# Row maxima first on SyncE's queue, a later reciprocal, and queries and keys loaded by halves of a head

## The chip, the cores and the metric

One of the cores of a Trainium2 chip runs the whole program. The metric is the device time of one execution in microseconds (us), the median of three runs.

## What is computed

The reference has two layers. The first normalises x by groups, runs three attention blocks over the 3x3 patches of the image, and ends in a convolution; the second makes a convolution's weights from the patches themselves. Nearly all of the time, and all of the change, lies in the three attention blocks:

```python
for wr, br, wqkv, we, be in (three sets of weights):
    cols = unfold(t)                               # (4, 288, 4096): 3x3 patches
    cols_n = layernorm_cols(cols, ln_g, ln_b)
    cols = emha(cols_n, wr, br, wqkv, we, be) + cols
    t = fold(cols)                                 # overlapping patches are added up

def emha(x, wr, br, wqkv, we, be):                 # 8 heads of 18, 4096 tokens in 4 spans of 1024
    xr = jnp.einsum('bdn,ed->ben', x, wr) + br[None, :, None]
    q, k, v = jnp.split(xr.transpose(0, 2, 1) @ wqkv.T, 3, axis=-1)
    ...                                            # to (b, heads, spans, 1024, 18)
    attn = softmax(einsum('bhsnd,bhsmd->bhsnm', q, k) * SCALE)
    o = einsum('bhsnm,bhsmd->bhsnd', attn, v)
    ...
    return jnp.einsum('ben,fe->bfn', o, we) + be[None, :, None]
```

Each head attends within a span only: 1024 by 1024 scores, four times a head.

## The kernel before

Three layers of four images make 12 units, each of 8 heads: 96 steps, one head n a step, in a software pipeline. A step has four quarters s (one span each) of eight tiles i of 128 tokens, each tile in two halves of 512 columns; q = 8 s + i counts the tiles. Two steps, an even one (par = 0) and an odd one (par = 1), make one turn r of the hardware loop. `steps` lays them out: steps 0 to 9 project ahead only (`pre`), steps 10 to 85 also fold (`pre` and `post`), steps 86 to 95 fold without projecting. The projection runs ten chunks ahead of the attention (LEAD), the fold behind it.

What each engine does in step n:

- PE (TensorE): per tile and half `p1` (L725, scores of head n+1 with its keys, into `two`, only for the row maxima), `p2` (L733, transposed scores of head n with the maxima as three further rows, into `score`), and `pv` (L744, weighted sums and denominators, into `wsum`). Between them stand `turn_c` (the transpose of the maxima, at i = 3 of quarters 0 and 2), the projection `qkv` (L689, from tile q = 9 on, where it waits for w_in, the projection weights wc of this step), and in even steps the four parts of the `fold` (L716, at tiles 1, 3, 5, 7 of quarter 0). PE works in order. It waits for c_stored ahead of quarters 0 and 2, and for qk_in (the loaded queries and keys of head n+1) ahead of each quarter.
- DVE (VectorE): `row_max` (L1133) of every `two` tile of head n+1; `split_c` and `take_c` (L1157) make the negative maxima into three bf16 rows cT, for the second half of head n in quarter 0 and for the first half of head n+1 in quarter 2; in even steps `invert_den` (L1163), the reciprocal of the denominators of the last head pair, at h = 9 (the tenth half tile) of quarter 1; and the projection's scaling and residues (L1121, L1127).
- ACT (ScalarE): the exponentials (L942), and `take_o`, which empties `wsum` into On.
- POOL (GpSimd): the values' copies (L1301), the multiplication of the fold's input by the reciprocals (L1317), bf16 parts (L300, L302).
- SP (SyncE): every DMA of the kernel is issued here, in program order, on one queue. An issue that waits holds all that follow it.

Queries and keys go through DRAM (qkp) as three bf16 parts. `load_qk(n, par, s)` loads quarter s of head n by six DMAs: three query blocks (of 3, 2 and 1 copies of a part, L428 to L430) and three key blocks (L431 to L433), 432 KB together. The tiles Q6 and K6 (Q and K in the trace) have two buffers; the load of head n+2 goes into the buffer that head n leaves, so quarter s waits until `p2` of head n has done that quarter, and is issued when PE begins the next one. The loads of the last quarter are issued as the next step begins. `store_c` (L439) copies cT into the rows of Q6 that hold the maxima, three DMAs of 4 KB. `store_o` (L450) writes On into o_pad, `load_den` (L462) reads a head pair's denominators back from it once all of them have landed, `store_rden` (L470) writes the reciprocals. `load_weights` (wc and cq, L405 and L406) and `load_image` (T3c, L394) open a step on SP, after the last issues of the step before (`store_part`, L413); in odd steps `load_fold` and `load_we` follow (L482 to L495).

Within the quarters of a step SP's order was: load_qk of that quarter for head n+2; store_c(n, par, 1) in quarter 0; store_o; in even steps load_den in quarter 0, store_rden in quarter 1; store_c(n+1, 1-par, 0) in quarter 2; store_part.

Of the kernel before, what the change touches and what calls it, by code (L numbers as in the profile page):

```python
# [23 lines left out]
HEADS = 8  # L24
DH = E // HEADS
SPLIT = 4
# [7 lines left out]
KT = SPAN // P  # L34
# [65 lines left out]
def preact_block(nc, LAYERS, B, x, ln_g, ln_b, wr, br, wqkv, we, conv_w, conv_b,  # L100
# [8 lines left out]
    with ExitStack() as ctx:  # L109
# [8 lines left out]
        def csem(name):  # L118
            counted.append(sem(name))
            return counted[-1]  # L120
# [116 lines left out]
        part_stored = [csem(f"part_stored{i}") for i in range(3)]  # L237
        vt_ready = csem("vt_ready")
        vt_used = csem("vt_used")
        qk_in = [[csem(f"qk_in{par}_{s}") for s in range(SPLIT)] for par in range(2)]  # L240
        p1_ready = csem("p1_ready")
        max_done = csem("max_done")
        c_step = csem("c_step")
# [89 lines left out]
        def _(sp):  # L333
# [83 lines left out]

            def load_qk(n, par, s):

                sp.wait_ge(p2_ready, START + 64 * n + 16 * s - 112)  # L420
                for t in range(3):
                    sp.wait_ge(part_stored[t], START + 16 * (CHUNKS * (n // HEADS) + 2 * s + 2))
                sp.nop(nofuse=True)
                tok = slice(s * SPAN, (s + 1) * SPAN)
                h = (n % HEADS) * DH
                q = qkp[(n // HEADS) % 2, :, bass.ds(h, DH), tok]
                kk = qkp[(n // HEADS) % 2, :, bass.ds(h + E, DH), tok]
                sp.dma_start(Q6[0:3 * DH, par, tok], q[0:1].to_broadcast([3, DH, SPAN])).then_inc(qk_in[par][s], 16)  # L428
                sp.dma_start(Q6[3 * DH:5 * DH, par, tok], q[1:2].to_broadcast([2, DH, SPAN])).then_inc(qk_in[par][s], 16)
                sp.dma_start(Q6[5 * DH:6 * DH, par, tok], q[2]).then_inc(qk_in[par][s], 16)  # L430
                sp.dma_start(K6[0:3 * DH, par, tok], kk[0:3]).then_inc(qk_in[par][s], 16)  # L431
                sp.dma_start(K6[3 * DH:5 * DH, par, tok], kk[0:2]).then_inc(qk_in[par][s], 16)
                sp.dma_start(K6[5 * DH:6 * DH, par, tok], kk[0]).then_inc(qk_in[par][s], 16)  # L433
# [81 lines left out]
                        store_part(g, t)  # L515
            for n in range(2):
                load_image(LEAD - 1 + n, 1 - n)
                for s in range(SPLIT):
                    load_qk(n, n, s)
                if n == 1:  # L520
                    store_c(0, 0, 0)
                for t in range(3):
                    store_part(LEAD - 2 + n, t)

            def step(n, r, par, pre, post, first=False, nxt=True, ahead=True):
                g, p = n + LEAD, r - LEAD // 2
                if pre:
                    load_weights(g)
                    load_image(g + 1, 1 - par)
                if post and par == 1:  # L530
                    load_fold(p + 1)
                    load_we(p + 1)
                for s in range(SPLIT):
                    if ahead:
                        load_qk(n + 2, par, s)
                    if s == 0:
                        store_c(n, par, 1)
                    if post and par == 0 and s == 1:
                        sp.wait_ge(post_in, START + 160 * (p + 1))
                        sp.nop(nofuse=True)  # L540
                    if s or not first:
                        store_o(n - (0 if s else 1), par if s else 1 - par, (s - 1) % SPLIT)
                    if par == 0 and s == 0 and not first:
                        load_den(r - 1)
                    if par == 0 and s == 1 and not first:
                        store_rden(r - 1)
                    if post and par == 0 and s == 1:
                        store_new(p)
                    if s == 2 and nxt:
                        store_c(n + 1, 1 - par, 0)  # L550
                    if pre and s == 2:
                        for i in range(SPLIT):
                            sp.wait_ge(qk_in[1 - par][i], START + 96 * (r + par + 1))
                        sp.nop(nofuse=True)
                        store_part(g, 0)
                    if pre and s == 3:
                        store_part(g, 1)
                        store_part(g, 2)
# [71 lines left out]
        def _(pe):  # L630
# [144 lines left out]

            def first_scores(k):

                if k % KT == 0:
                    pe.wait_ge(qk_in[0][k // KT], START + 96)
                for half in range(2):  # L780
                    p1(0, 0, k // KT, k % KT, half)

# [8 lines left out]
            def step(n, r, par, pre, post, first=False, nxt=True, ahead=True):  # L791
# [4 lines left out]
                for s in range(SPLIT):  # L796
                    if s % 2 == 0:
                        pe.wait_ge(c_stored[s // 2], START + 48 * (n + 1))
                    if nxt:
                        pe.wait_ge(qk_in[1 - par][s], START + 96 * (r + 1 + par))  # L800
                    for i in range(KT):
                        q = KT * s + i
                        for half in range(2):
                            if nxt:
                                p1(n + 1, 1 - par, s, i, half)
                            p2(n, par, s, i, half)
                            if half == 0 and i % 2 and i >= 3:
                                pv(n, s, i - 3)
                                pv(n, s, i - 2)
                            if half == 0 and i == 1 and (s or not first):  # L810
                                pv(n - (0 if s else 1), (s - 1) % SPLIT, KT - 2)
                                pv(n - (0 if s else 1), (s - 1) % SPLIT, KT - 1)
                            if half == 0 and post and par == 0 and q in fold_slots:
                                fold(p, fold_slots.index(q), 2 * g - 1 if pre else 2 * UN, p + 1)
                        if i == 3 and s == 0:
                            turn_c(n, 1)
                        if i == 3 and s == 2 and nxt:
                            turn_c(n + 1, 0)
                        if pre:
                            if 1 <= q < 5:  # L820
                                stats(g, aux[1], q - 1)
                            if q == 12:
                                spread_rstd(g, aux[1][:, :])
                            if q in qkv_slots:
                                k = qkv_slots.index(q)
                                qkv(g, par, k // 3, k % 3, folded, g - LEAD + 2)
                            if q in (27, 28):
                                turn_v(g, q - 27)
# [201 lines left out]
        def _(dve):  # L1030
# [175 lines left out]
            def step(n, r, par, pre, post, first=False, nxt=True, ahead=True):  # L1206
                g, p = n + LEAD, r - LEAD // 2
                for s in range(SPLIT):
                    for i in range(KT):
                        q = KT * s + i  # L1210
                        for half in range(2):
# [8 lines left out]
                                take_c(n, 1)  # L1220
                            if h == 7 and s == 2 and nxt:
                                take_c(n + 1, 0)
                            if h == 9 and s == 1 and par == 0 and not first:
                                invert_den(r - 1)
                            if pre and 5 <= q < 12 and 2 * (q - 5) + half < 13:
                                inverse_std(g, 2 * (q - 5) + half, aux[1])
# [211 lines left out]
```

## Time and profile before

| | |
|---|---|
| Median of three runs | 8402.65 us (8384.46 to 8405.12) |
| Profiled execution | 8427.33 us |
| Its span, first to last instruction | 8425.5 us |
| Mean granted TensorE clock | 0.957 of 2.4 GHz |
| PE busy | 7664.7 us (91%) |
| DVE busy | 4985.8 us (59%) |
| ACT busy | 4032.8 us (48%) |
| POOL busy | 1520.7 us (18%) |
| Queue of SyncE's DMAs | 492340 packets, 492.67 MB, 22.1% of 16 DMA engines |

Times are from the start of the profiled span. The prologue ends at about 431 us, the 96 steps at about 7235 us, and the rest is the last folds and the second layer. Idle time stands behind the instruction that ended it, with its releaser; only idle time of the engine that bounds a stretch costs time. A row of a stretch gives its start and end, its length, the busy time (and instructions) of PE, PEld, DVE, ACT and POOL in it, the granted clock, the mean share of the 16 DMA engines at work and what they moved in GB/s. The granted clock is given in shares of full speed; it has two levels, 1.0 and 0.5 (2.4 and 1.2 GHz).

### The profile page before, as it was taken

What the parts mean: (1) busy time and instruction counts of PE and PEld (TensorE: products, weight loads), DVE (VectorE), ACT (ScalarE), POOL (GpSimd) and SP (SyncE); (2) the same over time, 40 slices, a digit from 0 to 9 for tenths busy, and PEclk for the clock granted to TensorE, in tenths of its full rate; (3) what the DMA queues carried; (4) which work ended last, traced back from release to release, by engine and by line L of the source; (5) the groups of instructions that cost most, each with busy time, mean ns of one, the idle gap of its engine ahead of it and who ended that gap; (6) DMA issues with size and microseconds to landing.
All of it is one profiled execution on the core that took longest, in us unless ns stands there. A gap on an engine that the chain in (4) does not pass through costs nothing.

```text
span 8425.5 us, 186127 instructions
## 1 busy us (share of the span) xinstructions
PE 7664.7 (91%) x52148; PEld 3159.6 (38%) x52148; DVE 4985.8 (59%) x9805; ACT 4032.8 (48%) x7374; POOL 1520.7 (18%) x1509
## 2 busy tenths in 40 slices
PE   3899989999999999999999999999999989579999
PEld 1333333333334333333333343333333333233333
DVE  3577756666666666666676666666666666112222
ACT  0156645555555555555555555555555656200000
POOL 0211112212222222212122222222122100110000
PEclk9799989999999999999999999999999999789999
DMA  3212222222222222222222222222222211211100
GB/s 68 63 51 62 59 60 65 74 62 74 63 64 74 59 73 63 73 63 74 62 75 64 70 67 65 73 58 73 62 74 65 65 45 53 51 38 29 29 17 5
DMA packets 493064, 502.51 MB, mean 60 GB/s; under 512 B 248064, under 2 KB 374640, under 8 KB 491972
## 3 DMA queue, kind: packets, MB, share of 16 engines
q1 hardware_dynamic: 492340, 492.67, 22.1%
q8 instruction: 477, 7.82, 0.4%
q14 instruction: 247, 2.02, 0.1%
HBM read 351.86 MB, written 138.27 MB: 58 GB/s over the span
## 4 chain that ended last, share of the span: by engine, by line
PE 67%; SPq 12%; DVE 8%; DMA 6%; issue 6%; POOL 1%; ACT 1%; DVEq 0%; ACTq 0%; POOLq 0%
PE two L725 14%; PE wsum L744 14%; PE aux L689 10%; PE score L733 9%; PE score L880 8%; DVE mxs L1133 6%; PE aux L716 5%; DMA Q<-cT 3%; SPq L439 2%; SPq L450 1%; PE two L866 1%; DMA den_t<-o_pad 1%; SPq L428 1%; PE aux L664 1%; PE misc L889 1%
## 5 line engine op out<-in xcount | busy, mean ns | idle before, releaser
L1133 DVE TENSOR_REDUCE mxs<-two 128x1 f32<-128x512 f32 x6144 | 4053.9, 686 | 2027.7 <-PE two L725 2008.6
L942 ACT ACTIVATE Pt<-score 128x512 f32<-128x512 f32 x6144 | 3531.8, 598 | 2853.0 <-PE score L733 2756.8
L725 PE MATMUL two<-K,Q 108*128 108x512 bf16 x6144 | 2410.7, 393 | 413.1 <-DVE mxs L1133 239.9
L733 PE MATMUL score<-Q,K 111*128 111x512 bf16 x6144 | 2378.7, 388 | 9.8 <-ACT Pt L942 8.3
L744 PE MATMUL wsum<-Pt,Vh 128*32 128x256 f32 x24576 | 1682.2, 392 | 4.4 <-issue 4.2
L725 PEld LDWEIGHTS two<-K,Q 108*128 108x128 bf16 x6144 | 621.1, 101 | 2328.5 <-DVE mxs L1133 1811.0
L689 PE MATMUL aux<-T3c,wc 96*108 96x512 f32 x2304 | 1245.5, 629 | 20.9 <-DVE qn L1121 15.8
L744 PEld LDWEIGHTS wsum<-Pt,Vh 128*32 128x32 f32 x24576 | 650.3, 110 | 896.6 <-issue 526.2
L733 PEld LDWEIGHTS score<-Q,K 111*128 111x128 bf16 x6144 | 603.6, 98 | 514.8 <-ACT Pt L942 235.6
L1301 POOL COPY Vh<-Vall 128x144 f32 (+1 forms) x384 | 117.2, 305 | 3543.6 <-PE wsum L744 3543.3
L880 PE MATMUL score<-Vall,w2s 96*128 x1536 | 674.6, 595 | 0.0
L1261 DVE TENSOR_TENSOR Pt<-score,D 128x512 f32<-128x512 f32 x256 | 177.1, 692 | 655.4 <-PE score L880 624.1
L716 PE MATMUL aux<-OPc,wes 81*32 81x256 f32 x6912 | 443.8, 404 | 106.7 <-POOL OPc L1317 104.6
L689 PEld LDWEIGHTS aux<-T3c,wc 96*108 96x108 f32 x2304 | 421.2, 184 | 243.2 <-issue 74.4
L880 PEld LDWEIGHTS score<-Vall,w2s 96*128 96x128 f32 x1536 | 290.5, 191 | 382.2 <-issue 355.4
L300 POOL CAST parts<-resid 108x512 bf16<-108x512 f32 x258 | 158.2, 613 | 1467.5 <-DVE resid L1127 1467.5
L716 PEld LDWEIGHTS aux<-OPc,wes 81*32 81x32 f32 x6912 | 238.6, 115 | 279.2 <-issue 145.6
L1317 POOL TENSOR_TENSOR OPc<-OPc,Rb 80x2376 f32<-80x2376 f32 x48 | 250.7, 5224 | 463.8 <-DMA tq<-t_pad 463.8
L302 POOL TENSOR_TENSOR parts<-resid,parts 108x512 bf16<-108x512 f32 x258 | 298.3, 1156 | 20.9
L1121 DVE TENSOR_TENSOR qn<-aux,rstd 108x512 f32<-108x512 f32 x384 | 261.2, 682 | 68.3 <-ACT rstd L918 58.0
L1127 DVE SCALAR_TENSOR_TENSOR resid<-qn,cq,parts 108x512 f32<-108x512 f32 x288 | 231.5, 804 | 3.1 <-ACT parts L924 3.1
L924 ACT ACTIVATE parts<-qn,cq 108x512 bf16<-108x512 f32 x288 | 206.9, 722 | 46.3 <-DVE qn L1121 46.3
(122 smaller groups left out, 3347.6 us busy)
## 6 DMA issues: line engine op xcount, KB each, us to landing
qkp<-parts SPq DMA_DIRECT2D x192, 324.0 KB
wc<-wc_all SPq DMA_DIRECT2D x87, 486.0 KB
Q<-qkp SPq DMA_DIRECT2D x384, 108.0 KB
K<-qkp SPq DMA_DIRECT2D x384, 108.0 KB
OPc<-o_pad SPq DMA_DIRECT2D x48, 742.5 KB
Rb<-rden_pad SPq DMA_DIRECT2D x192, 185.6 KB
o_pad<-On SPq DMA_DIRECT2D x1536, 20.6 KB
Q<-qkp SPq DMA_DIRECT2D x384, 72.0 KB
```

Of the source, the lines that this page charges most:

```text
L302: eng.tensor_tensor(parts[:, t, 2, :], resid[:, t, :], parts[:, t, 1, :], ALU.subtract).then_inc(l_done, 1)
L689: last = mm(aux[t % 2][0:MT, :], wc[:, i * 3 * E + t * MT:i * 3 * E + (t + 1) * MT], T3c[:, par, i:i + ROWS, :].rearrange("p y x -> p (y x ...
L716: last = mm(aux[0][32 * j:32 * j + 32, 0:4 * IMG], wes[:, tap * 32:(tap + 1) * 32], OPc[:, a, y:y + 4, 2 - jj:2 - jj + IMG], start=(tap == ...
L725: mm(two[:, i, :], Q6[0:PROD, par, tile], K6[0:PROD, par, s * SPAN + i * BANK:s * SPAN + (i + 1) * BANK], start=True, stop=True).then_inc( ...
L733: mm(score[i][:, :], K6[:, par, tile], Q6[:, par, s * SPAN + i * BANK:s * SPAN + (i + 1) * BANK], start=True, stop=True).then_inc(p2_ready, 1)
L744: last = mm(wsum[32 * j:32 * j + 32, 0:QB], Vh[:, s % 2, kt, :], Pt[:, kt % 4, j * QB:(j + 1) * QB], start=(kt == 0), stop=(kt == KT - 1))
L880: last = mm(gbank[m % 2], w2s[:, i * 1024 + m * P:i * 1024 + (m + 1) * P], taps(b, c, i), start=(i == 0), stop=(i == 2))
L942: act.activation(Pt[:, kt % 4, i * BANK:(i + 1) * BANK], score[i][:, :], ACT.Exp, scale=SCALE).then_inc(exp_done, 1)
L1121: dve.tensor_tensor(qn[:, t, :], aux[t % 2][0:MT, :], rstd[0:MT, :], ALU.mult).then_inc(qn_ready, 1)
L1127: dve.scalar_tensor_tensor(out=resid[:, t, :], in0=qn[:, t, :], scalar=cq[:, t:t + 1], in1=parts[:, t, 0, :], op0=ALU.add, op1=ALU.subtrac ...
L1133: dve.tensor_reduce(mxs[:, s // 2, i, (s % 2) * 8 + q:(s % 2) * 8 + q + 1], two[:, i, :], AX_X, ALU.max).then_inc(max_done, 1)
L1317: pool.tensor_tensor(OPc[0:NR, :, :, :].rearrange("c a y x -> c (a y x)"), OPc[0:NR, :, :, :].rearrange("c a y x -> c (a y x)"), Rb[:, :, ...
```

## The change

Three things. Queries and keys are loaded by halves of a head (2048 tokens, 864 KB) in place of quarters: six DMAs twice as long, issued in quarters 1 and 3 of SP's program once `p2` of head n has done both quarters of that half; the four semaphores qk_in of a buffer become two, and PE waits for them ahead of quarters 0 and 2. On SP, store_c goes ahead of everything else in its quarter, and load_qk behind it; store_rden moves from quarter 1 to quarter 3, ahead of that quarter's load. On DVE, `invert_den` moves from quarter 1 to quarter 2 (h = 9 in both).

```diff
--- before.py
+++ after.py
@@ -237,7 +237,7 @@
         part_stored = [csem(f"part_stored{i}") for i in range(3)]
         vt_ready = csem("vt_ready")
         vt_used = csem("vt_used")
-        qk_in = [[csem(f"qk_in{par}_{s}") for s in range(SPLIT)] for par in range(2)]
+        qk_in = [[csem(f"qk_in{par}_{s}") for s in range(SPLIT // 2)] for par in range(2)]
         p1_ready = csem("p1_ready")
         max_done = csem("max_done")
         c_step = csem("c_step")
@@ -417,16 +417,16 @@
 
             def load_qk(n, par, s):
 
-                sp.wait_ge(p2_ready, START + 64 * n + 16 * s - 112)
+                sp.wait_ge(p2_ready, START + 64 * n + 32 * s - 96)
                 for t in range(3):
-                    sp.wait_ge(part_stored[t], START + 16 * (CHUNKS * (n // HEADS) + 2 * s + 2))
+                    sp.wait_ge(part_stored[t], START + 16 * (CHUNKS * (n // HEADS) + 4 * s + 4))
                 sp.nop(nofuse=True)
-                tok = slice(s * SPAN, (s + 1) * SPAN)
+                tok = slice(2 * s * SPAN, 2 * (s + 1) * SPAN)
                 h = (n % HEADS) * DH
                 q = qkp[(n // HEADS) % 2, :, bass.ds(h, DH), tok]
                 kk = qkp[(n // HEADS) % 2, :, bass.ds(h + E, DH), tok]
-                sp.dma_start(Q6[0:3 * DH, par, tok], q[0:1].to_broadcast([3, DH, SPAN])).then_inc(qk_in[par][s], 16)
-                sp.dma_start(Q6[3 * DH:5 * DH, par, tok], q[1:2].to_broadcast([2, DH, SPAN])).then_inc(qk_in[par][s], 16)
+                sp.dma_start(Q6[0:3 * DH, par, tok], q[0:1].to_broadcast([3, DH, 2 * SPAN])).then_inc(qk_in[par][s], 16)
+                sp.dma_start(Q6[3 * DH:5 * DH, par, tok], q[1:2].to_broadcast([2, DH, 2 * SPAN])).then_inc(qk_in[par][s], 16)
                 sp.dma_start(Q6[5 * DH:6 * DH, par, tok], q[2]).then_inc(qk_in[par][s], 16)
                 sp.dma_start(K6[0:3 * DH, par, tok], kk[0:3]).then_inc(qk_in[par][s], 16)
                 sp.dma_start(K6[3 * DH:5 * DH, par, tok], kk[0:2]).then_inc(qk_in[par][s], 16)
@@ -515,7 +515,7 @@
                         store_part(g, t)
             for n in range(2):
                 load_image(LEAD - 1 + n, 1 - n)
-                for s in range(SPLIT):
+                for s in range(SPLIT // 2):
                     load_qk(n, n, s)
                 if n == 1:
                     store_c(0, 0, 0)
@@ -531,10 +531,14 @@
                     load_fold(p + 1)
                     load_we(p + 1)
                 for s in range(SPLIT):
-                    if ahead:
-                        load_qk(n + 2, par, s)
                     if s == 0:
                         store_c(n, par, 1)
+                    if s == 2 and nxt:
+                        store_c(n + 1, 1 - par, 0)
+                    if par == 0 and s == 3 and not first:
+                        store_rden(r - 1)
+                    if ahead and s % 2:
+                        load_qk(n + 2, par, s // 2)
                     if post and par == 0 and s == 1:
                         sp.wait_ge(post_in, START + 160 * (p + 1))
                         sp.nop(nofuse=True)
@@ -542,14 +546,10 @@
                         store_o(n - (0 if s else 1), par if s else 1 - par, (s - 1) % SPLIT)
                     if par == 0 and s == 0 and not first:
                         load_den(r - 1)
-                    if par == 0 and s == 1 and not first:
-                        store_rden(r - 1)
                     if post and par == 0 and s == 1:
                         store_new(p)
-                    if s == 2 and nxt:
-                        store_c(n + 1, 1 - par, 0)
                     if pre and s == 2:
-                        for i in range(SPLIT):
+                        for i in range(SPLIT // 2):
                             sp.wait_ge(qk_in[1 - par][i], START + 96 * (r + par + 1))
                         sp.nop(nofuse=True)
                         store_part(g, 0)
@@ -775,8 +775,8 @@
 
             def first_scores(k):
 
-                if k % KT == 0:
-                    pe.wait_ge(qk_in[0][k // KT], START + 96)
+                if k % (2 * KT) == 0:
+                    pe.wait_ge(qk_in[0][k // (2 * KT)], START + 96)
                 for half in range(2):
                     p1(0, 0, k // KT, k % KT, half)
 
@@ -796,8 +796,8 @@
                 for s in range(SPLIT):
                     if s % 2 == 0:
                         pe.wait_ge(c_stored[s // 2], START + 48 * (n + 1))
-                    if nxt:
-                        pe.wait_ge(qk_in[1 - par][s], START + 96 * (r + 1 + par))
+                    if nxt and s % 2 == 0:
+                        pe.wait_ge(qk_in[1 - par][s // 2], START + 96 * (r + 1 + par))
                     for i in range(KT):
                         q = KT * s + i
                         for half in range(2):
@@ -1220,7 +1220,7 @@
                                 take_c(n, 1)
                             if h == 7 and s == 2 and nxt:
                                 take_c(n + 1, 0)
-                            if h == 9 and s == 1 and par == 0 and not first:
+                            if h == 9 and s == 2 and par == 0 and not first:
                                 invert_den(r - 1)
                             if pre and 5 <= q < 12 and 2 * (q - 5) + half < 13:
                                 inverse_std(g, 2 * (q - 5) + half, aux[1])
```

## Rows read from the trace of the kernel before

**Rows 1.** The page: span; busy time, share and instructions of each engine.

```profile
span 8425.5 us, 186127 instructions
...
PE 7664.7 (91%) x52148; PEld 3159.6 (38%) x52148; DVE 4985.8 (59%) x9805; ACT 4032.8 (48%) x7374; POOL 1520.7 (18%) x1509
```

**Rows 2.** Steps 9, 41, 42, 59, 11-85, half clock: length, busy PE/PEld/DVE/ACT/POOL, clock, DMA.

```profile
1032.83:1096.97 64.14, 62.43 (x444) 25.79 (x442) 47.96 (x97) 41.19 (x77) 12.73 (x15) 1.00 0.21 60
3374.68:3439.58 64.90, 62.59 (x443) 25.77 (x442) 48.09 (x97) 41.18 (x77) 18.63 (x17) 1.00 0.33 88
3439.58:3518.04 78.46, 72.80 (x587) 30.98 (x586) 48.61 (x99) 41.33 (x77) 12.73 (x15) 0.96 0.19 52
4675.01:4745.45 70.44, 65.29 (x444) 26.45 (x442) 49.64 (x97) 41.29 (x77) 18.61 (x17) 0.95 0.32 81
1210.90:6620.10 5409.20, 5104.00 (x38480) 2134.01 (x38478) 3633.90 (x7275) 3095.44 (x5701) 1179.15 (x1201) 0.97 0.25 68
3476.40:3483.20 6.80, 5.18 (x16) 1.73 (x20) 4.17 (x7) 2.40 (x4) 0.00 (x0) 0.50 0.00 0
```

**Rows 3.** PE's timeline in steps 41, 42, 59: start, us, work [idle <- releaser].

```profile
3391.80 1.02 PE L689 MATMUL aux<-T3c,wc 96*108 96x512 f32 x2
...
3464.59 0.59 PE L689 MATMUL aux<-T3c,wc 96*108 96x512 f32 x1
...
4709.78 0.61 PE L725 MATMUL two<-K,Q 108*128 108x512 bf16 x1 [3.44 <-DMA Q<-cT]
```

**Rows 4.** The waits, whole span: us in total, times, longest us.

```profile
DVE rden_t L1163 <- DMA den_t<-o_pad: 265.6, 47, 47.8
...
PE two L725 <- DMA Q<-cT: 51.8, 36, 3.4
```

**Rows 5.** DVE's timeline in step 42.

```profile
3476.86 0.55 DVE L1163 RECIPROCAL rden_t<-den_t 128x64 f32<-128x64 f32 x1 [5.13 <-DMA den_t<-o_pad]
...
3497.44 0.69 DVE L1133 TENSOR_REDUCE mxs<-two 128x1 f32<-128x512 f32 x1 [0.83 <-PE two L725]
```

**Rows 6.** SyncE's timeline of DMA issues in steps 41 and 42.

```profile
3375.03 0.85 SPq L428 DMA_DIRECT2D Q<-qkp  x1
...
3383.37 0.35 SPq L405 DMA_DIRECT2D wc<-wc_all  x1
...
3384.89 1.36 SPq L394 DMA_DIRECT2D T3c<-t_pad  x3
...
3430.59 1.84 SPq L439 DMA_DIRECT2D Q<-cT  x3
...
3462.10 0.84 SPq L428 DMA_DIRECT2D Q<-qkp  x1
...
3466.79 2.49 SPq L439 DMA_DIRECT2D Q<-cT  x3
...
3473.89 1.29 SPq L462 DMA_DIRECT2D den_t<-o_pad  x2
```

**Rows 7.** SyncE's timeline in the prologue.

```profile
383.67 0.74 SPq L428 DMA_DIRECT2D Q<-qkp  x1
...
406.86 1.86 SPq L439 DMA_DIRECT2D Q<-cT  x3
```

**Rows 8.** The c stores (tile cT) of 400 to 414 us, issue to landing.

```profile
DMA to landing us min/median/max: 2.3/2.3/3.6
```

**Rows 9.** DMA rate, 344 to 369.4 us (loads back to back), 40 slices.

```profile
GB/s 37 120 55 29 77 116 58 68 113 74 68 116 71 71 113 71 58 74 113 61 61 77 74 97 55 71 77 58 106 52 52 52 48 52 52 52 52 126 235 221
```

**Rows 10.** Two stretches of step 41, 10.3 and 12.3 us into it, as rows 2.

```profile
3385.00:3386.00 1.00, 0.87 (x5) 0.29 (x3) 0.99 (x3) 0.77 (x2) 0.00 (x0) 1.00 0.97 291
3387.00:3388.00 1.00, 1.00 (x18) 0.42 (x18) 0.78 (x4) 0.60 (x2) 0.00 (x0) 1.00 1.09 153
```

**Rows 11.** Tile T3c in step 41, issue to landing.

```profile
DMA to landing us min/median/max: 3.7/3.8/4.9
```

**Rows 12.** PE's waits in the prologue, 340 to 441 us.

```profile
PE two L725 <- DMA K<-qkp: 7.8, 1, 7.8
```

## The prediction

> **What bounds the kernel now.** I read the page first, then busy time by steps, the waits, and the timelines of PE, DVE and SyncE. PE is busy 7664.7 of 8425.5 us [rows 1], and a step in which it hardly waits lasts 64.14 us at the full granted clock: step 9 [rows 2]. That is PE's own pace. (A step runs from the first score matmul, L733, of a head to that of the next, counted from 0; "odd" is par = 1.) From step 10 on every even step also folds, in its first quarter. The first projection matmul starts 17.1 us into odd step 41 (3391.80 - 3374.68) and 25.0 us into even step 42 (3464.59 - 3439.58) [rows 2, 3]. So the fold costs 7.9 us, and a quiet even step would last 72.0 us.
>
> The 75 steps 11 to 85 take 5409.2 us [rows 2]. Quiet ones would take 38 x 64.1 + 37 x 72.0 = 5101 us, so 308 us go to stalls. Measured like the sample rows, the 38 odd steps add up to 2520.1 us (mean 66.3) and the 37 even ones to 2889.1 us (mean 78.1): an odd step loses 2.2 us on mean, an even one 6.1 us.
>
> The waits name both [rows 4]. In even steps DVE waits for the denominators (47 waits, 265.6 us; without the one of 47.8 us, which is the tail's, 4.7 us each), and PE starves behind DVE. In odd steps PE waits for the maxima's rows (DMA Q<-cT: 36 waits, 51.8 us, longest 3.4). The clock adds to both: in step 42 DVE waits 5.13 us [rows 5], and the 6.8 us that follow are granted 0.50, which is 1.2 in place of 2.4 GHz [rows 2]. Step 59, with a c wait of 3.44 us on PE [rows 3], lasts 70.44 us at 0.95 [rows 2]. It loses 6.3 us, 1.8 us for each us of wait. That factor prices every PE stall below.
>
> **Part 1: the denominators.** SyncE works in order. In step 42 it issues quarter 0 of queries and keys at 3462.10, only when PE begins its second quarter, then the c rows at 3466.79, then old output rows, and den_t at 3473.89 [rows 6]; DVE goes on at 3476.86 [rows 5], in the middle of that quarter. After the change nothing that waits for PE's second quarter stands before load_den, only the c rows, whose ct_ready comes in the first. So den_t is issued in the first quarter, and DVE asks for it a quarter later than now. Even with the load priced in part 3 ahead of it, it lands over 20 us before it is asked for: the wait goes. 37 even steps x 6.1 = -224 us. Even steps 2 to 8 and 10 are in part 3. Of the last steps 86 to 92 gain 4 x 6 = -24 us (94 is quiet already). The reciprocal itself (0.55 us) moves just behind the tenth maximum of the third quarter; there DVE idles 0.83 us [rows 5], so it costs 0; without that cover 46 x 0.55 = 25 us. store_rden moves behind store_part(g, 0) in the same even step; its reader, load_fold, is issued after the next step has begun, so 0. SyncE issues 12 load DMAs a step in place of 24; it isn't on the path: 0.
>
> **Part 2: the maxima's rows.** For the next head they are issued once DVE has them, about half into the third quarter, in place of the fourth (3430.59 in step 41 [rows 6]). For the same head's second half they no longer stand behind quarter 0. But they still stand behind the load that starts the step, and that is now a half: in an odd step the bytes ahead of them are the same (one half for two quarters). So I don't count this wait as gone by itself; bounds 0 and -83 us (38 x 2.2). It goes if PE comes later to the third quarter, which part 3 says.
>
> **Part 3: the halves.** Here the change costs. In the prologue four quarters are issued without a pause from 383.67 us on, then three c stores of 4 KB, the last at about 408.1 [rows 7]. That one lands 3.6 us later, at 411.7, against 2.3 for the others [rows 8]. So the stores wait for what was issued ahead of them, and four quarters take 411.7 - 383.7 - 2.3 = 25.8 us (the last term is a store with nothing ahead), 6.4 us each. Where nothing else moves, the loads run at 48 to 52 GB/s [rows 9], far below the 291 GB/s of other transfers with all engines full [rows 10]. They are bound by their bytes, so a half should take 6.4 us more than a quarter.
>
> The Trainium skill (DMA: Bandwidth & Descriptors, Rules for kernel authors) says why: a leading zero-stride broadcast of c copies confines a DMA to at most c of the 16 engines, and these loads lead with 3 and 2 copies. The plateau of rows 9 agrees.
>
> The load that starts each step (3375.03; quarter 3 now, half 1 then) waits for the same event in both kernels. Behind it in SyncE's order and on the DMA engines stand output rows, two parts and, issued at 3383.37, wc, the projection weights of this very step [rows 6]. T3c is queued right behind wc; its three DMAs, issued from 3384.89 to 3385.9 [rows 6], take 3.7 to 4.9 us [rows 11], so they land 13.9 to 16.1 us into the step. I put wc in the middle, 14.9 us, and PE wants it at 17.1 us in an odd step (25.0 in a folding even one): now it has 2.2 us to spare. With 6.4 us more wc lands at 20.3 to 22.5 us, and PE stands 3.2 to 5.4 us in every odd step; even steps keep 2.5 us or more. wc's last rows now move while all 16 DMA engines are full [rows 10]; later most engines are done with their share, which may give back up to 1 us. I take 3.7 us, near the lower end. What is queued behind this wait is all of PE: scores, weighted sums, projection.
>
> Price: 3.7 us x 1.7 to 1.8 for the clock = 6.3 us. 38 odd steps: 64.1 + 6.3 = 70.4 against 66.3, +156 us; the c wait is hidden then, as PE reaches the third quarter 6 us later. The early steps have no fold's transfers beside them, and I take 5.5 us: odd ones (1 to 9) 5 x 5.5 = +28 us; even ones (2 to 8) lose what the denominators give them, 0. In the prologue PE's wait of 7.8 us for the first quarter [rows 12] becomes one for a half, +6 us; the first fold (step 10) is loaded behind a half, +6 us, which eats that step's gain of 6.
>
> **Sum** against the profiled execution, 8427.3 us (its span 8425.5 [rows 1]): -224 - 24 + 156 + 28 + 6 = -58, so 8369 us. The median of the three runs is 24.7 us lower, 8402.65; I predict 8345 us.
>
> **The rivals.** A, wc isn't late: a load's time would be mostly a fixed cost, a half costing what a quarter did. Then -224 - 24 - 6 (step 10) - 20 (steps 2 to 8), and 0 to -83 for the c rows: 8403 less 274 to 357 = 8046 to 8129. Against it: a 4 KB store lands in 2.3 us and a quarter takes 6.4 [rows 7, 8]. By the Trainium skill (same page and section) small transfers should be coalesced, since under 64 KB one mostly pays overhead. By that rule the halves would gain; rows 8 and 9 speak against it here. Chance 0.2.
>
> B, slower than before: the same queue, but wc lands with T3c's last row, at 22.5 us. PE waits 5.4 us, 9.7 us a step: 38 x 7.5 (73.8 against 66.3) + 5 x 9.7 + 4 x 4.6 + 6 - 248 = +110, 8513 us. The change turns into a loss from 7.3 us a step on (47 steps x 7.3 = 343 us, against 248 - 6 and the old stalls of these steps, 83 + 20), a wait of 4.1 us. For it: wc would meet the fold's transfers, which already keep the engines full 12 us into the step [rows 10]. Against it: the late rows are few and have free engines beside them. Chance 0.2 for a wait over 4.3 us.
>
> C, the change doesn't do what it says, den_t is still late: SyncE would have to stand at the c rows into the second quarter. Then +190 us from the halves alone, 8590 us; 0.02.
>
> **How the numbers follow.** Forecast 0.58: a wait of 3.1 to 4.3 us, 8300 to 8410 us. The range 8090 to 8470 leaves out half of A (0.1), a third of B (0.07) and C. A measurement of this kernel tells about 0.3% (25 us) from no change. Faster by more: three quarters of the forecast and A, 0.63; within: 0.16; slower: B and C, 0.21.
>
> **What would show it.** Right: DVE's reciprocal never waits inside the loop; no half clock in even steps, which last 72 us; in odd steps a new PE wait of 3 to 4 us before L689, 17 us into the step, for DMA wc<-wc_all, half clock behind it, steps near 70 us and no c wait. Wrong: no wait before L689 (A); L689 starting after 21.4 us (B); a PE wait in the third quarter of even steps (the reciprocal's cover); den_t issued after the first quarter (C).

## The result and the profile after

The changed kernel takes 8424.72 us (median of 12 runs, 8415.45 to 8437.13); the kernel before, run beside it, 8402.18 us (12 runs, 8383.8 to 8422.21). The ratio is 1.0028, 95% interval 1.0018 to 1.0038: slower by 22.5 us, where 57 us less were forecast (8345). The sign is the other one, though the time lies inside the range of 8090 to 8470. The profiled execution took 8420.37 us, 4 us under the median of its kernel; that of before (8427.33) lay 25 us above the median of its own.

The page of the kernel after, span and busy time, answers [rows 1]:

```profile
span 8418.3 us, 182301 instructions
...
PE 7643.5 (91%) x52148; PEld 3157.4 (38%) x52148; DVE 4984.0 (59%) x9805; ACT 4031.2 (48%) x7374; POOL 1521.2 (18%) x1509
```

Stretches of the kernel after, columns as in [rows 2]: steps 9, 41, 42 and 59, steps 11 to 85 together, the half clock of step 41, and two stretches of 4 us at 2 and 10 us into step 41.

```profile
1065.99:1135.26 69.27, 64.33 (x443) 26.19 (x442) 48.06 (x97) 41.25 (x77) 12.72 (x15) 0.98 0.19 55
3394.11:3465.49 71.38, 65.43 (x443) 26.42 (x442) 48.05 (x97) 41.26 (x77) 18.66 (x17) 0.95 0.30 80
3465.49:3537.51 72.02, 70.32 (x588) 30.47 (x586) 48.71 (x99) 41.22 (x77) 12.73 (x15) 1.00 0.19 56
4684.83:4755.88 71.05, 65.29 (x444) 26.48 (x442) 48.06 (x97) 41.27 (x77) 18.65 (x17) 0.95 0.31 80
1245.68:6619.98 5374.30, 5074.12 (x38479) 2130.54 (x38478) 3628.36 (x7275) 3093.21 (x5701) 1179.75 (x1201) 0.98 0.25 68
...
3414.47:3421.29 6.82, 5.65 (x10) 1.92 (x10) 1.52 (x4) 1.45 (x3) 0.00 (x0) 0.50 0.75 145
...
3396.10:3400.10 4.00, 4.00 (x48) 2.22 (x40) 3.25 (x8) 2.81 (x6) 0.30 (x1) 1.00 0.28 83
3404.10:3408.10 4.00, 3.80 (x28) 1.31 (x28) 3.05 (x9) 2.34 (x5) 0.00 (x0) 1.00 0.66 193
```

The even step 42 has become quiet: 72.02 us at the full clock, against 78.46 at 0.96 in [rows 2]. The odd step 41, which was quiet at 64.90, now takes 71.38 at 0.95, and step 9, which was at PE's pace, 69.27. Added up over steps 11 to 85: the 37 even steps fell from 2889.1 to 2664.3 us (-224.8, 72.0 each), the 38 odd ones rose from 2520.1 to 2710.0 (+189.9, 71.3 each). The difference, -35, is that of the two stretches (5409.20 and 5374.30).

The waits of the kernel after, whole span, as [rows 4] (us in total, times, longest us):

```profile
POOL OPc L1317 <- DMA tq<-t_pad: 735.3, 47, 33.3
...
PE aux L689 <- DMA cq<-cq_all: 203.6, 47, 5.2
...
DVE rden_t L1163 <- DMA den_t<-o_pad: 47.8, 1, 47.8
...
ACT On L949 <- DMA o_pad<-On: 14.5, 4, 4.2
...
PE wsum L744 <- ACT On L949: 13.8, 4, 4.1
```

The two waits of [rows 4] are gone: DVE waits for den_t once, in the tail, and no wait of PE for Q<-cT stands in the list. In their place PE waits 47 times, 203.6 us, before the projection's first matmul: in the 38 odd steps of the loop 4.53 us on mean, in steps 1 to 9 3.5. The wait is put down to cq because cq is issued right behind wc on the same semaphore (w_in). It is the new PE wait before L689 that the prediction named.

PE's timeline in step 41 of the kernel after, as [rows 3]:

```profile
3415.64 2.01 PE L689 MATMUL aux<-T3c,wc 96*108 96x512 f32 x2 [4.24 <-DMA cq<-cq_all]
```

The first projection matmul starts 21.53 us into the step (3415.64 - 3394.11); in [rows 3] it was 17.1. The 6.82 us around it are granted 0.50, that is 1.2 GHz, as the row above shows: the stall costs 7.2 us (71.3 - 64.1) for 4.53 us of wait, 1.58 us for each.

SyncE's timeline in steps 41 and 42 of the kernel after, as [rows 6]:

```profile
3394.45 0.86 SPq L428 DMA_DIRECT2D Q<-qkp  x1
...
3403.69 1.75 SPq L405 DMA_DIRECT2D wc<-wc_all  x1
3405.72 0.82 SPq L406 DMA_DIRECT2D cq<-cq_all  x1
3407.02 2.60 SPq L394 DMA_DIRECT2D T3c<-t_pad  x3
...
3416.93 2.35 SPq L439 DMA_DIRECT2D Q<-cT  x3
...
3465.86 0.84 SPq L428 DMA_DIRECT2D Q<-qkp  x1
...
3488.54 1.30 SPq L462 DMA_DIRECT2D den_t<-o_pad  x2
```

wc is issued 9.6 us into the step, 0.9 later than before (8.7), and its wait ends only at 21.5. den_t is issued 23.0 us into step 42 (before: 34.3), 1.2 us behind the end of its first quarter and so a little later than forecast, but DVE asks for it at 49.9 and nobody waits. The reciprocal, in DVE's timeline of step 42, a quarter later than in [rows 5], has no idle time in front and 0.42 us two instructions on:

```profile
3515.41 0.54 DVE L1163 RECIPROCAL rden_t<-den_t 128x64 f32<-128x64 f32 x1
3515.87 0.62 DVE L1133 TENSOR_REDUCE mxs<-two 128x1 f32<-128x512 f32 x1
3516.91 0.69 DVE L1133 TENSOR_REDUCE mxs<-two 128x1 f32<-128x512 f32 x1 [0.42 <-PE two L725]
```

### The profile page after: what moved, and what is told of

Its sections match the earlier page's. It is cut to its first block, busy times and chain, and to the rows that moved or that the text cites. A ratio compares the mean times of both kernels' runs of the same rounds, so it can differ in the third digit from the quotient of the medians.

```text
span 8418.3 us, 182301 instructions
## 1 busy us (share of the span) xinstructions
PE 7643.5 (91%) x52148; PEld 3157.4 (38%) x52148; DVE 4984.0 (59%) x9805; ACT 4031.2 (48%) x7374; POOL 1521.2 (18%) x1509
## 4 chain that ended last, share of the span: by engine, by line
PE 74%; DVE 8%; DMA 8%; SPq 5%; issue 4%; POOL 1%; ACT 0%; DVEq 0%; ACTq 0%; POOLq 0%
PE wsum L744 16%; PE two L725 15%; PE aux L689 13%; PE score L733 10%; PE score L880 8%; DVE mxs L1133 6%; DMA cq<-cq_all 6%; PE aux L716 5%; PE two L866 1%; SPq L405 1%; PE misc L889 1%; SPq L450 1%; PE aux L674 1%; PE aux L701 1%; PE aux L700 1%
## 5 line engine op out<-in xcount | busy, mean ns | idle before, releaser
L1133 DVE TENSOR_REDUCE mxs<-two 128x1 f32<-128x512 f32 x6144 | 4061.8, 686 | 2239.3 <-PE two L725 2217.2
L725 PE MATMUL two<-K,Q 108*128 108x512 bf16 x6144 | 2403.6, 392 | 205.6 <-DVE mxs L1133 68.3
L744 PE MATMUL wsum<-Pt,Vh 128*32 128x256 f32 x24576 | 1654.1, 387 | 16.1 <-ACT On L949 13.8
L689 PE MATMUL aux<-T3c,wc 96*108 96x512 f32 x2304 | 1274.7, 642 | 224.4 <-DMA cq<-cq_all 203.6
L725 PEld LDWEIGHTS two<-K,Q 108*128 108x128 bf16 x6144 | 624.5, 102 | 2105.3 <-DVE mxs L1133 1645.1
L689 PEld LDWEIGHTS aux<-T3c,wc 96*108 96x108 f32 x2304 | 425.6, 188 | 456.8 <-issue 295.1
L1317 POOL TENSOR_TENSOR OPc<-OPc,Rb 80x2376 f32<-80x2376 f32 x48 | 251.1, 5230 | 735.3 <-DMA tq<-t_pad 735.3
L1121 DVE TENSOR_TENSOR qn<-aux,rstd 108x512 f32<-108x512 f32 x384 | 261.4, 683 | 72.0 <-ACT rstd L918 66.3
L664 PEld LDWEIGHTS aux<-mean_w,vsum 96*128 96x128 f32 x1376 | 203.3, 193 | 45.6 <-issue 1.1
```

Source lines behind the costliest of these rows:

```text
L689: last = mm(aux[t % 2][0:MT, :], wc[:, i * 3 * E + t * MT:i * 3 * E + (t + 1) * MT], T3c[:, par, i:i + ROWS, :].rearrange("p y x -> p (y x ...
L725: mm(two[:, i, :], Q6[0:PROD, par, tile], K6[0:PROD, par, s * SPAN + i * BANK:s * SPAN + (i + 1) * BANK], start=True, stop=True).then_inc( ...
L744: last = mm(wsum[32 * j:32 * j + 32, 0:QB], Vh[:, s % 2, kt, :], Pt[:, kt % 4, j * QB:(j + 1) * QB], start=(kt == 0), stop=(kt == KT - 1))
L1121: dve.tensor_tensor(qn[:, t, :], aux[t % 2][0:MT, :], rstd[0:MT, :], ALU.mult).then_inc(qn_ready, 1)
L1133: dve.tensor_reduce(mxs[:, s // 2, i, (s % 2) * 8 + q:(s % 2) * 8 + q + 1], two[:, i, :], AX_X, ALU.max).then_inc(max_done, 1)
L1317: pool.tensor_tensor(OPc[0:NR, :, :, :].rearrange("c a y x -> c (a y x)"), OPc[0:NR, :, :, :].rearrange("c a y x -> c (a y x)"), Rb[:, :, ...
```

## The experiments

Two theories stood. **The head-of-line theory:** the half that opens each step fills the few DMA engines to which it is confined, wc stands behind it, and PE behind wc; the moves on SyncE and DVE are good by themselves. **Its rival:** something else in the new order (the maxima's rows ahead of the load, the reciprocal in the third quarter) costs the odd steps. Times are medians; each ratio is to the kernel before on the same chip: 8397.06 us beside quarters in the new order, the halves alone, the weights ahead and one copy to a DMA; 8385.03 beside the denominators alone, the rows alone and quarters with one copy; 8389.51 beside the half further back.

**Quarters in the new order.** Against the kernel after, only the loads go back to quarters (the semaphores and the slices with them):

```diff
-                    if ahead and s % 2:
-                        load_qk(n + 2, par, s // 2)
+                    if ahead:
+                        load_qk(n + 2, par, s)
```

> The order and the reciprocal's place of the changed kernel, but loads by quarters as before. Queue theory (the projection weights wc stand behind the load that opens a step on two or three DMA engines, and a half is too long there): wc lands near 15 us into the step again, no PE wait before L689, odd steps 64.3 us, even steps 72.0 as in the changed kernel, and no c wait, since one quarter less stands ahead of the c stores. From the changed kernel's 8424.7: 38 x 7.0 + 9 x 5.8 + 20 for the last odd steps = 340 less, about 8080 us (8050 to 8110). Rival (the new order itself delays wc): odd steps stay at 71 us, 8390 to 8430.

Measured: 8062.98 us, ratio 0.9600 (0.9584 to 0.9616). Steps 41, 42 and 11 to 85 of this run:

```profile
3229.08:3293.22 64.14, 62.42 (x443) 25.79 (x442) 47.97 (x97) 41.18 (x77) 18.64 (x17) 1.00 0.33 89
3293.22:3365.23 72.01, 70.30 (x587) 30.41 (x586) 48.70 (x99) 41.22 (x77) 12.73 (x15) 1.00 0.20 57
1185.35:6290.13 5104.78, 4974.22 (x38479) 2107.43 (x38478) 3631.98 (x7275) 3089.96 (x5701) 1179.56 (x1201) 1.00 0.26 72
```

Both kinds of step run at PE's own pace and the full clock: the 75 steps take 5104.8 us, where quiet ones would take 5101. So the two moves are worth 334 us (8397 - 8063), and the halves cost 362 us (8425 - 8063): all of it, and the 22 to 28 us by which the kernel after lies above the one before (8402 beside it, 8397 here). The rival falls. With the run of one copy to a DMA below this is the fastest version.

**The halves alone.** The order on SyncE and the place of the reciprocal are those of before:

```diff
                 for s in range(SPLIT):
-                    if s == 0:
-                        store_c(n, par, 1)
-                    if s == 2 and nxt:
-                        store_c(n + 1, 1 - par, 0)
-                    if par == 0 and s == 3 and not first:
-                        store_rden(r - 1)
                     if ahead and s % 2:
                         load_qk(n + 2, par, s // 2)
+                    if s == 0:
+                        store_c(n, par, 1)
...
-                            if h == 9 and s == 2 and par == 0 and not first:
+                            if h == 9 and s == 1 and par == 0 and not first:
```

> Loads by halves with SyncE's old order and the reciprocal at its old place. Queue theory: as in the changed kernel, wc late, odd steps 71.3 us. The denominators come early without the moves, because no load stands ahead of load_den in quarter 0 any more: den_t lands near 26 us into an even step, the reciprocal asks for it at 31 us, even steps 72.0 us; 8415 to 8435 us, no difference from the changed kernel. Rival (the moves carry the even steps' gain): even steps stay near 78 us, 37 x 6 = 225 us more, 8650 us.

Measured: 8425.98 us, ratio 1.0037 (1.0022 to 1.0051). Step 41, and two waits, of this run:

```profile
3400.98:3472.28 71.30, 65.11 (x443) 26.39 (x442) 48.06 (x97) 41.28 (x77) 18.70 (x17) 0.95 0.31 80
```

```profile
PE aux L689 <- DMA cq<-cq_all: 206.3, 47, 5.7
...
DVE rden_t L1163 <- DMA den_t<-o_pad: 48.0, 1, 48.0
```

It is the kernel after, to 1.3 us. With halves no load stands in the even quarters of SyncE's program, so neither den_t nor the maxima's rows stand behind a load of their own quarter, whatever the order; the moves then add nothing. For the -224 us of the even steps part 1 gave two reasons together, no load ahead of den_t and a later reciprocal; here the first is enough by itself.

**The denominators alone, and the maxima's rows alone,** both on the kernel before, with its quarters. The first takes the reciprocal to quarter 2 and store_rden to quarter 3, the second puts both store_c ahead of the load:

```diff
-                            if h == 9 and s == 1 and par == 0 and not first:
+                            if h == 9 and s == 2 and par == 0 and not first:
```

> The kernel before with the reciprocal a quarter later and store_rden in quarter 3; loads by quarters, ahead of the c stores as before. If the even steps' loss is DVE's wait for den_t: it is asked for at 48 us and lands at 37 us, even steps 72.0 us, odd ones keep their c wait (66.3 us on mean): 8402 - 225 - 20 (steps 2 to 8) - 6 - 24 = 8127 us (8100 to 8160). Rival (another wait stands behind it in the even steps): over 8200 us.

```diff
                 for s in range(SPLIT):
-                    if ahead:
-                        load_qk(n + 2, par, s)
                     if s == 0:
                         store_c(n, par, 1)
+                    if s == 2 and nxt:
+                        store_c(n + 1, 1 - par, 0)
+                    if ahead:
+                        load_qk(n + 2, par, s)
...
-                    if s == 2 and nxt:
-                        store_c(n + 1, 1 - par, 0)
```

> The kernel before with store_c ahead of load_qk in its quarter, nothing else. If the odd steps' c wait comes from the quarter that stands ahead of the c stores: they land some 6 us earlier (near 25 us, wanted at 31.4), odd steps 64.3 us, even steps unchanged at 78: 8402 - 83 - 5 = 8315 us (8300 to 8340). Rival (the fold's transfers, not the quarter, hold them): c wait stays, 8390 to 8410 us.

Measured: the denominators alone 8108.53 us, ratio 0.9663 (0.9638 to 0.9687), even steps 72.0; the rows alone 8259.73 us, ratio 0.9848 (0.9830 to 0.9866), odd steps 64.3, even ones 76.0. The wait that each leaves, the first run's and then the second's:

```profile
PE two L725 <- DMA Q<-cT: 32.3, 32, 3.3
```

```profile
DVE rden_t L1163 <- DMA den_t<-o_pad: 215.8, 47, 48.1
```

Each removes its own wait of [rows 4] and leaves the other's; a later reciprocal, too, is enough by itself for the even steps. The second run was 40 us faster than its lowest expectation: with the rows ahead of the load the queue behind them moves up too (den_t is issued 32.4 us into step 42, 34.3 before), so the even steps gained 2 us as well (78.1 to 76.0). That counts twice when the two gains are added (277 + 125 = 402 us, together they gave 334).

**The weights ahead of the half.** Against the kernel after: the half that opens a step is issued behind the next weights of that step.

```diff
                 if pre:
                     load_weights(g)
+                if nxt and not first:
+                    load_qk(n + 1, 1 - par, 1)
+                if pre:
                     load_image(g + 1, 1 - par)
...
-                    if ahead and s % 2:
-                        load_qk(n + 2, par, s // 2)
+                    if ahead and s == 1:
+                        load_qk(n + 2, par, 0)
```

> The changed kernel with the second half's load issued behind load_weights of the next step in place of ahead of it; all else is the same. Queue theory: the wait before L689 is gone. The c stores of an odd step still stand behind the same bytes (one half, T3c, the fold's rows), land at 32 to 33 us and are wanted at 31.4: odd steps 65.5 to 67.5 us, early steps 64.2. 8425 - 38 x 4.8 - 9 x 5.8 = 8190 us (8150 to 8240). Rival (the DMA engines as a whole are too full at the start of a step, whatever the order): wc late still, over 8350 us.

Measured: 8140.45 us, ratio 0.9693 (0.9676 to 0.9709), below the expected 8150 to 8240. The wait before L689 is gone, and the early steps are quiet (64.1 us): the cost of the halves is wc's place in the queue. But odd steps still lose 2.0 us (66.2), in the third quarter, and not by the cause that was expected there (PE waiting for the maxima's rows). GpSimd's, VectorE's and PE's timelines in step 53 of this run, where L1320, L1130, L1136 and L728 are L1317, L1127, L1133 and L725 of before:

```profile
4109.60 5.22 POOL L1320 TENSOR_TENSOR OPc<-OPc,Rb 80x2376 f32<-80x2376 f32 x1 [11.39 <-DMA tq<-t_pad]
```

```profile
4111.55 3.81 DVE L1130 SCALAR_TENSOR_TENSOR resid<-qn,cq,parts 108x512 f32<-108x512 f32 x1
4115.29 0.68 DVE L1136 TENSOR_REDUCE mxs<-two 128x1 f32<-128x512 f32 x1
```

```profile
4116.03 0.61 PE L728 MATMUL two<-K,Q 108*128 108x512 bf16 x1 [2.31 <-DVE mxs L1136]
```

VectorE's residue, which takes 0.74 us elsewhere, lasts 3.81 and ends at 4115.36, 0.54 us behind the multiplication (4109.60 + 5.22 = 4114.82). The maximum behind it is late, and PE waits 2.31 us for the tile. The residue is stretched in all 38 odd steps of the loop (to 1.4 to 3.9 us), and PE waits behind it in 37. The image and the fold's loads stood behind the half, so the multiplication started near 28 us of the step; in the kernel before it started near 26, and stretched the same instruction by more than 0.3 us in 19 of 38.

**The half further back.** To test that, the fold's loads and the maxima's rows too are issued ahead of the half (against the kernel after):

```diff
                     if s == 0:
                         store_c(n, par, 1)
+                        if nxt and not first:
+                            load_qk(n + 1, 1 - par, 1)
...
-                    if ahead and s % 2:
-                        load_qk(n + 2, par, s // 2)
+                    if ahead and s == 1:
+                        load_qk(n + 2, par, 0)
```

> The kernel after, with the half that opens a step moved further back than in the run that only put the next step's weights ahead of it: now the image, in odd steps the fold's loads, and the maxima's rows of this step's second half are issued ahead of it too. In that run odd steps still lost 2.0 us (66.2 against 64.1): L1127 of VectorE (there L1130), which reads two tiles, lasted 2.4 to 3.9 us in place of 0.74 whenever it began while GpSimd's multiplication OPc (5.2 us, from about 28.1 us of the step) was running, and ended just behind it; the maxima behind it came late and PE waited. Theory 1: that is all that is left, and OPc starts late because its loads stand behind the half. With the fold's loads ahead, OPc starts near 25 us as with quarters, the projection weights and the maxima's rows are early too: odd steps 64.1 to 64.6, even ones 72.0, 8060 to 8090 us. Rival: what PE waited for at the third quarter was the half itself (its last rows, needed from 31.4 us on); it is now issued some 10 us later, so the wait would grow: odd steps over 67 us, 8180 us or more.

Measured: 8276.65 us, ratio 0.9876 (0.9847 to 0.9905): the time lies where the rival had it (8180 us or more, odd steps over 67), but not by its cause. There is no wait for the half, and the residues no longer stretch, as theory 1 had it. But the multiplication did not start at 25 us; it started at 17.5, as soon as GpSimd was free, and met another instruction of VectorE. GpSimd, VectorE and PE in step 41 of this run (L727, L1135 are L725, L1133 of before):

```profile
3328.11 5.19 POOL L1319 TENSOR_TENSOR OPc<-OPc,Rb 80x2376 f32<-80x2376 f32 x1
```

```profile
3328.30 5.03 DVE L1113 SCALAR_TENSOR_TENSOR guess<-nw,guess 128x4 f32<-128x4 f32 x1
3333.24 0.68 DVE L1135 TENSOR_REDUCE mxs<-two 128x1 f32<-128x512 f32 x1
...
3335.18 0.15 DVE L1113 SCALAR_TENSOR_TENSOR guess<-nw,guess 128x4 f32<-128x4 f32 x1
```

```profile
3333.98 0.56 PE L727 MATMUL two<-K,Q 108*128 108x512 bf16 x1 [3.52 <-DVE mxs L1135]
```

An instruction on 128x4 elements that takes 0.15 us takes 5.03, in all 38 odd steps, and ends with the multiplication (3333.33 and 3333.30). PE waits 3.52 us and the odd step takes 70.1. The multiplication's start has moved, and with it what it meets: the two runs show the collision, and that the landing of the fold's loads decides what it hits. Early and late steps are quiet here.

**One copy to a DMA.** The kernel after, each half loaded by twelve DMAs of one copy (18 rows each) in place of six of up to three copies; the bytes are the same, and the counts that are waited for are doubled:

```diff
-                sp.dma_start(Q6[0:3 * DH, par, tok], q[0:1].to_broadcast([3, DH, 2 * SPAN])).then_inc(qk_in[par][s], 16)
...
+                for block in range(6):
+                    at = slice(block * DH, (block + 1) * DH)
+                    sp.dma_start(Q6[at, par, tok], q[(0, 0, 0, 1, 1, 2)[block]]).then_inc(qk_in[par][s], 16)
+                    sp.dma_start(K6[at, par, tok], kk[(0, 1, 2, 0, 1, 0)[block]]).then_inc(qk_in[par][s], 16)
```

> The changed kernel with each load as twelve DMAs of one copy (18 rows) in place of six of 3, 2 and 1 copies; the same bytes to the same places, and as many issues a step as before the change. Queue theory (the copies' count confines a load to two or three DMA engines): 18 rows spread over more engines, the half is through some 5 to 6 us after its first issue, wc lands before 15 us, c before 28 us, and every step is quiet: odd 64.2, even 72.0, 8050 to 8110 us. Rival (bytes from DRAM set the pace of a load, not its engines): the half still takes 14 us, 8400 to 8430 us.

Measured: 8064.90 us, ratio 0.9609 (0.9591 to 0.9627). Four us of step 41, which starts at 3226.70, 2 us into it (columns as above), and PE's first projection matmul (L687 here):

```profile
3228.70:3232.70 4.00, 4.00 (x48) 2.21 (x38) 3.23 (x8) 2.79 (x6) 0.30 (x1) 1.00 0.57 153
```

```profile
3243.82 1.02 PE L687 MATMUL aux<-T3c,wc 96*108 96x512 f32 x2
```

In the same stretch the kernel after has a DMA share of 0.28 at 83 GB/s: of the 16 DMA engines 9.1 are at work here, 4.5 there. By the trace's DMA records the half is through 7.9 us into the step in place of 16.1, and L689 is back at 17.1. So it is not the bytes of a half that block the queue but the few engines that they are bound to; this is the rule of the Trainium skill that the prediction named (DMA: Bandwidth & Descriptors, Rules for kernel authors), and the trace agrees with it from both sides now.

**Quarters with one copy to a DMA,** the same edit on the first experiment:

```diff
-                sp.dma_start(Q6[0:3 * DH, par, tok], q[0:1].to_broadcast([3, DH, SPAN])).then_inc(qk_in[par][s], 16)
...
+                    sp.dma_start(Q6[at, par, tok], q[(0, 0, 0, 1, 1, 2)[block]]).then_inc(qk_in[par][s], 16)
+                    sp.dma_start(K6[at, par, tok], kk[(0, 1, 2, 0, 1, 0)[block]]).then_inc(qk_in[par][s], 16)
```

> Loads by quarters in the changed kernel's order, and each as twelve DMAs of one copy: 48 load issues a step in place of 24 before and 12 in the changed kernel. If only waits that the loads' queue makes are left to win, this is as fast as the better of the two single edits, 8050 to 8110 us. Rival (48 issues of about 0.35 us and their waits fill SyncE's time, or the engines' rows collide): over 8110 us.

Measured: 8074.27 us, ratio 0.9627 (0.9609 to 0.9644). Nothing is left to gain by it: the steps of the loop take 64.4 and 72.0 us, PE's own pace to within 0.3 us, as with either edit alone.

## Why the prediction came out as it did

The mechanism was the one named: the half holds up wc, and PE waits for wc before L689. But that wait was sized too small, one loss was put at nothing, and the base was too low. Together they turned a forecast gain of 57 us into a loss of 22.5.

**Right.** Part 1: -224.8 us in the even steps of the loop where -224 stood, the four late even steps -23.5 where -24 stood, the reciprocal free. Of its two reasons one would have done. Part 2: no c wait is left in the loop's odd steps, since PE reaches the third quarter later: in step 41 the rows land at 32.9 us, and PE comes at 38.7 (before: 32.2). Of part 3 the sign, the place (L689), the half clock behind it, and that even steps of the loop lose nothing: all as the list of what would show it had it. The prologue cost +4 for +6.

**The step that failed** is the size of PE's wait for wc in part 3, the term "I take 3.7 us, near the lower end". The raw bounds of that step were 3.2 to 5.4 us; the measured wait is 4.53 us in the loop, close to their middle, 4.3. Where wc stood before was taken rightly: by the trace's semaphore events w_in was complete 14.89 us into the loop's odd steps on mean, where 14.9 stood. In the kernel after it is complete at 21.53, 6.6 us later; the forecast had 5.9 (to 17.1 + 3.7 = 20.8: 6.4 for the longer load, less what late rows would get back). What was too small is the cost of the longer load. In step 41 the half took 14.1 us and the quarter of before 6.9, so 7.2 more and not 6.4. By the trace's DMA records most of the half's rows of 4096 bytes take 0.159 us each, and from 9 to 12.5 us of the step some 12 come in each us, as from two engines; but 14 of the 16 that start between 12.6 and 14.7 us, while other engines move the parts, wc and T3c, take 0.21 to 0.48. Spread over two engines, these rows alone lose about 0.9 us. The late rows of wc did find free engines, as the reduction had it (8 of the last 12 of 96 rows took 0.20 us each), but what they gave back, about 0.6 us, is less than the half had lost. The price for each us of wait was lower than taken (1.58 for 1.7 to 1.8). Together: 71.3 us an odd step for 70.4, +190 for +156; steps 0 to 9 +34 for +28, the difference in the even ones, which were put at 0.

**The loss not seen** is in the late odd steps 87 to 93, which went from 225.2 to 243.1 us together. There is no projection in them and no wait for wc, so the sum had nothing for them. But the output rows too stand behind the half: ACT cannot empty wsum while they are stored from On (the row ACT On <- DMA o_pad, 14.5 us in 4 waits), and PE waits for ACT (the row PE wsum <- ACT On, 13.8 us in 4 waits). It gives +18 us, and the late steps -7 where -24 stood. The two runs that issue those output rows ahead of the half have no such wait. With the half further back the four steps take 220.2 us; with only the weights ahead of it they still take 239.7, by waits for the maxima's rows and for VectorE's maxima.

**The base.** The sum from one profiled execution to the other came to -7 (8427.33 to 8420.37) for -58: 34 us from the odd steps, 17 from the late steps, 6 from the early ones, -3.5 from step 10 and -2 from the prologue. The other 29 us of the miss are the 24.7 us by which the profile of before lay above its median, which were carried over to the kernel after, whose profile lies 4 below its own. So profile against profile the changed kernel is 7 us faster, and the sign of the medians hangs on these 29 us too; where in the profiled execution of before they lie, no run shows.

**The rivals.** It went B's way: the same queue, L689 starting after 21.4 us, and 47 waits of 203.6 / 47 = 4.33 us, where B put the loss from 4.1 us on. But B's limit in time, 7.3 us a step, was not reached (7.2 in the loop): profile against profile, the waits before L689 alone leave a gain. B's own wait of 5.4 us (8513) was too long, as 3.7 was too short. C's sign, den_t issued after the first quarter, came by 1.2 us, without C's cause or its price. A (8046 to 8129) is where the kernel goes when wc is not late and nothing else has become late, as the runs with quarters (8063) and with one copy to a DMA (8065) show; the two that only issue the half later stay above it (8140 and 8277). The rule of coalescing that was weighed there (the Trainium skill, DMA: Bandwidth & Descriptors, Rules for kernel authors) would make the halves a gain; measured, they cost 362 us against quarters in the same order.

## What to carry to other kernels

A DMA's size is a latency for all that is queued behind it on the same engines: before loads are merged, find the transfer behind them that has the least slack, and take the middle of the bounds for its new landing when the slack decides the sign. A load that few engines carry because of its leading copies was better split by copies than merged by length (8065 us for 8425). When a wait is removed in one place, ask what else was issued behind the same transfer, here output rows and the fold's loads.

## What the runs showed of the hardware

A VectorE instruction with two input tiles in SBUF, however small, stands still while GpSimd multiplies: 5.03 us for 0.15 and 3.81 for 0.74, ending within 0.6 us of GpSimd's. The maxima beside it, with one input, kept their 0.7 us, and so did the scaling L1121, which has two inputs but reads one of them from PSUM (0.68 us in all 37 odd steps of the kernel before in which it ran beside the multiplication). The Trainium skill states it (SBUF — State Buffer, Who interferes with whom): a VectorE instruction with two SBUF inputs contends with a GpSimd instruction that reads SBUF, and the contention is an exclusive lock. The traces agree. In the kernel after the multiplication starts near 32 us, and stretches the residue in one of the loop's 38 odd steps only (0.88 us).

Rows of a load on few engines slow down when the other engines are at work (0.159 us alone, mostly 0.21 to 0.48 beside them), so a rate read in a quiet stretch, as in [rows 9], is the best that a busy one gives.
